# Three stage buffers and five x slots in a triangular multiplication

**Trace summary.** The page is one execution under the profiler, slowest core; times in us unless marked ns, Lnnn a source line. Parts: engine busy times, 40 slices in busy tenths (PEclk is TensorE's granted clock), DMA queues, the critical chain, the costliest instruction groups (busy, mean ns, idle before and its releaser), DMA issues.

```text
span 835.5 us, 14288 instructions; the slowest of 8 cores (819.1 to 835.5 us)
## 1 busy us (share of the span) xinstructions
PE 781.7 (94%) x5760; PEld 741.0 (89%) x5760; DVE 484.1 (58%) x1456; ACT 182.5 (22%) x394; POOL 142.6 (17%) x66
## 2 busy tenths in 40 slices
PE   4998999998999999999999999998869999999993
PEld 4998999998999998999989999888868788888882
DVE  0665676674767755776766641001000688888887
ACT  0000000000000000000000001000011499999996
POOL 0000000000000000000000000000000088888885
PEclk9899999999999999999999999999998999999997
DMA  7999999589999699997899999999997145555423
GB/s 178 310 282 295 320 314 316 184 241 288 317 321 333 204 243 309 313 314 248 237 292 314 290 285 348 340 342 340 339 339 297 51 153 202 200 191 190 178 102 152
DMA packets 84114, 219.56 MB, mean 263 GB/s; under 512 B 4816, under 2 KB 54992, under 8 KB 75984
## 3 DMA queue, kind: packets, MB, share of 16 engines
q1 hardware_dynamic: 82608, 218.12, 80.6%
q10 hardware_dynamic: 1440, 0.53, 0.4%
HBM read 151.52 MB, written 67.11 MB: 262 GB/s over the span
## 4 chain that ended last, share of the span: by engine, by line
PE 56%; DMA 22%; ACT 16%; issue 3%; DVE 2%; ACTq 0%; DVEq 0%
PE banks L406 34%; PE banks L146 13%; DMA ring<-ab_scratch 12%; ACT o_t L554 10%; PE banks L449 6%; DMA x_piece<-in_x_cols 5%; ACT x_t L540 5%; DMA ab_scratch<-stage 3%; DMA bias_ab<-in_L_conv_ba 2%; ACT gate L537 1%; DMA w_ab<-in_L_conv_Wb 1%; PE banks L435 1%; PE banks L489 1%; DVE resident L579 0%; DVE o_t L763 0%
## 5 line engine op out<-in xcount | busy, mean ns | idle before, releaser
L406 PE MATMUL banks<-w_ab,x_piece 128*128 128x128 f32 x3072 | 374.7, 281 | 21.1 <-DMA x_piece<-in_x_cols 6.9
L406 PEld LDWEIGHTS banks<-w_ab,x_piece 128*128 128x128 f32 x3072 | 364.3, 198 | 23.1 <-DMA x_piece<-in_x_cols 10.9
L579 DVE TENSOR_TENSOR resident<-banks,bias_ab 128x512 f32<-128x512 f32 x192 | 132.2, 688 | 172.4 <-DMA ab_scratch<-stage 76.8
L782 POOL TENSOR_TENSOR o_t<-o_t,gamma_b 128x1024 f32<-128x1024 f32 x30 | 71.0, 2365 | 682.0 <-ACT o_t L554 682.0
L449 PE MATMUL banks<-ring 128*128 128x256 f32 x512 | 134.1, 418 | 15.7 <-DMA ring<-ab_scratch 15.7
L449 PEld LDWEIGHTS banks<-ring 128*128 128x128 f32 x512 | 126.1, 335 | 23.7 <-DMA ring<-ab_scratch 21.7
L146 PE MATMUL banks<-resident 128*128 128x128 f32 x1024 | 132.5, 276 | 0.7 <-DVE stage L579 0.5
L146 PEld LDWEIGHTS banks<-resident 128*128 128x128 f32 x1024 | 123.3, 192 | 1.8 <-DVE stage L579 0.7
L525 ACT ACT_TABLE_LOAD x1 | 1.3, 1283 | 512.3 <-PE banks L449 512.3
L554 ACT ACTIVATE o_t<-banks,shift,scale 128x128 f32<-128x128 f32 x256 | 95.5, 459 | 1.3 <-DVE shift L704 1.2
L579 DVE TENSOR_TENSOR stage<-banks,bias_ab 128x512 f32<-128x512 f32 x128 | 86.9, 679 | 0.0
(11 more groups left out here) (28 smaller groups left out, 299.7 us busy)
## 6 DMA issues: line engine op xcount, KB each, us to landing
x_piece<-in_x_cols SPq DMA_DIRECT2D x160, 512.0 KB, 11.2
ab_scratch<-stage SPq DMA_DIRECT2D x48, 1024.0 KB, 11.7
ring<-ab_scratch SPq DMA_DIRECT2D x32, 1536.0 KB, 18.9
x_t<-in_x_tokens SPq DMA_DIRECT2D x16, 1024.0 KB, 5.9
out_dram<-o_t SPq DMA_DIRECT2D x15, 1024.0 KB, 3.9
out_dram<-o_t SPq DMA_DIRECT2D x4, 256.0 KB, 2.3
w_ab<-in_L_conv_Wb ACTq DMA_DIRECT2D x1, 64.0 KB, 5.9
bias_ab<-in_L_conv_bb ACTq DMA_DIRECT2D x1, 64.0 KB, 9.9
```

The costliest lines, as they stand in the source:

```text
L406: last = nc.tensor.matmul(c.ps_ab[:, step % PSUM_SLOTS, i, :], c.x_piece[:, (piece + 1) % X_SLOTS, i, :], c.w_ab[:, P:2 * P] if is_b else ...
L579: return nc.vector.tensor_tensor(out, products_of, bias, ALU.add)
L782: nc.gpsimd.tensor_tensor(tiles, tiles, by_row(c.gamma_b, rows), ALU.mult).then_inc(scaled, 1)
```

**Old kernel.**

- time, median of 3 runs: 829.73 us (829.12 to 856.11)
- the profiled execution's own time: 837.41 us
- its span on the slowest core: 835.5 us
- TensorE busy: 781.7 us (94%)
- VectorE busy: 484.1 us (58%)
- ScalarE busy: 182.5 us (22%)
- mean of all DMA over the span: 263 GB/s

**Task.**

```python
a = x @ Wa + ba                                  # x is [512, 512, 128]
b = x @ Wb + bb
g = sigmoid(x @ Wg + bg)
update = einsum('jic,jkc->ikc', a, b)            # per channel c, summed over the 512 rows j
x = x + (g * update) @ Wo + bo
out = (x - mean(x)) * rsqrt(var(x) + 1e-5) * gamma + beta   # over the 128 channels
```

**Modification.** A third stage buffer takes the bytes of two x slots. The pieces go to slots from 0 on instead of from 1 on, and the first three ring loads wait for other steps and stores, since other buffers now lie under them.

```diff
-X_SLOTS = 7
-STAGES = 2
+X_SLOTS = 5
+STAGES = 3
...
-                sp.dma_start(c.x_piece[:, (piece + 1) % X_SLOTS].rearrange("p i j -> p (i j)"),
-                             x_cols[piece]).then_inc(piece_in[(piece + 1) % X_SLOTS], 16)
+                sp.dma_start(c.x_piece[:, piece % X_SLOTS].rearrange("p i j -> p (i j)"),
+                             x_cols[piece]).then_inc(piece_in[piece % X_SLOTS], 16)
...
-            sp.wait_ge(projected, PROJECTED - 4)
+            sp.wait_ge(projected, PROJECTED - 2)
             stored_tiles(sp, 1)
             load_part(0)
-            sp.wait_ge(projected, PROJECTED - 1)
+            sp.wait_ge(projected, PROJECTED)
+            sp.wait_ge(stored[0], 16 * (len(jobs) // STAGES))
             stored_tiles(sp, 2)
             load_part(1)
             store_block(len(jobs) - 1)
-            sp.wait_ge(projected, PROJECTED)
-            sp.wait_ge(stored[0], 16 * (len(jobs) // STAGES))
+            sp.wait_ge(stored[1], 16 * (len(jobs) // STAGES))
             stored_tiles(sp, 3)
             load_part(2)
```

More of the change, by code:

```diff
@@ L400, in _ @@
                     piece = first_piece[n] + s
-                    pe.wait_ge(piece_in[(piece + 1) % X_SLOTS], 16 * (piece // X_SLOTS + 1))
+                    pe.wait_ge(piece_in[piece % X_SLOTS], 16 * (piece // X_SLOTS + 1))
                     if step >= PSUM_SLOTS:
@@ L406, in _ @@
                         last = nc.tensor.matmul(c.ps_ab[:, step % PSUM_SLOTS, i, :],
-                                                c.x_piece[:, (piece + 1) % X_SLOTS, i, :],
+                                                c.x_piece[:, piece % X_SLOTS, i, :],
                                                 c.w_ab[:, P:2 * P] if is_b else c.w_ab[:, 0:P],
```

**After the run.** The kernel now needs 2.4% more time.

The changed kernel is slower: the ratio to the kernel before is 1.0236, with a 95% interval of 1.0151 to 1.032, which is 849.3 us on the scale of the 829.73 us before (12.5 to 26.6 us more). Both plain medians of the comparison lie near 857 us, since several executions of either kernel had a die at a lower granted clock; the ratio leaves those out, and the rest took 846.2 to 852.1 us against 829.1 and 829.7.

The account below looks back on a forecast made before the run. In the projection, TensorE was taken to set the time where x pieces arrive early enough, the DMA queue elsewhere. 829.7 - 7 + 14 + 1.5 gave about 838 us, 8 times in 10 between 826 and 856 us.

Parts of the forecast that it names:

- the price of the slots: Projection stage: two x pieces less fetched ahead, 1 MB at 284 GB/s, cost 3.5 us per row tile, 14 us in all.
- The gain of the stage buffer: Projection stage: a third stage buffer removes about 7 us of TensorE's waits for the evacuation, not VectorE's 77 us.
- The seam to the ring products: End of the projection: the first two ring loads start two steps and one step later, costing 1 to 2 us.
- DMA engines that idle more during a pair of jobs that shares four pieces: Job pairs: one slot left to fetch ahead, so DMA engines, 88% busy there, idle more and fall further behind next.
- the lead of four steps: Plain projection steps: five slots ask for a piece 7.1 us ahead, seven gave 10.6; median landing 11.2 us.
- The other way out: Projection loads: fewer in flight land sooner, 7.1 us suffices, only the stage gain stays: 826 us; no separate chance given.

Follow-up runs that it names:

- the kernel with moved places: Against the seven-slot, three-stage kernel whose last b block overwrites the one before: five x slots, first ring load waiting two steps longer; ratio to the kernel before 1.0254.

**Why the prediction fell short.**

**What caused the outcome.** The two lost x slots made the kernel slower. With three stage buffers throughout, seven slots gave a ratio to the kernel before of 0.9926, six 1.0067 and five 1.0254: the two slots cost 3.3%, 27.2 us on the scale of 829.7 (roughly 18 to 36 us, the two half intervals added in squares). The changed kernel itself, at 1.0236, lies 25.7 us above the seven-slot one. With two stage buffers, five slots gave 1.0148, and that interval, 0.9984 to 1.0313, is too wide to tell whether the slots cost less there. No other part of the change was seen to cost time.

**The failed step: the price of the slots.** The prediction counted two pieces less, 1 MB at 284 GB/s, as 3.5 us for each of four row tiles, 14 us. That term measured 27.2 us.

The direction and the place were right. A job that shares nothing with another and has no resident products beside it takes 7.1 us and moves four pieces and one store, 3.1 MB, which would need 443 GB/s; over the 10 us in which the changed kernel ran into its stall, with the DMA engines full (1.01), the core moved 333 GB/s. Two such jobs, 6 and 7, stand in a row, so pieces fetched before them carry them; beyond the four pieces that a pair holds, the slots had room for three, and now for one. In the second to fourth row tile the DMA engines, full in both kernels, had to move 6.1 MB in these two jobs against 4.7 before, and the jobs took 18.9 us against 16.1.

The size was wrong, and the traces show a part of why. In the second to fourth row tile the mean core lost 3.7 us a tile against the kernel with seven slots and three stages, close to the 3.5 forecast. The first row tile lost 5.9 us (117.4 against 111.5 us). There no resident products run beside the first jobs, so more of them are plain, and jobs 2 and 4 were late as well (8.8 and 8.3 us against 7.3 and 7.2). In a second trace with five slots and three stages, that of the kernel with moved places, the first tile lost 9.6 us and the others 4.2 us each. In all the last projection matmul came 16.9 us later in the mean of the cores in the one trace (483.9 us against 467.0) and 22.0 us in the other (489.0), and 20.8 us later on the latest core in both.

The sum also priced only the missing bytes. Of the 16.9 us, some 12 are longer waits for x; the rest, 4.7 us, is time in which TensorE was busy with the same number of matmuls (455.0 us against 450.3 with seven slots, at a mean granted clock of 0.989 against 0.994; 457.8 us at 0.982 in the other trace). The prediction had no term for that. What the traces don't show of the 27.2 us lies within its interval.

On the rate, the Trainium skill (DMA: Bandwidth & Descriptors, section Bandwidth) says that when both cores of an HBM domain stream, each gets about 358 GB/s. The 333 GB/s over those 10 us lie under it, and single windows of 4 us in the same trace went up to 403 GB/s, above it. Whether the other core of the domain streamed in those microseconds isn't shown.

**The gain of the stage buffer, forecast at 7 us.** It held where the slots were kept: seven slots with three stages gained 6.1 us (1.9 to 10.5), far from the 76.8 us that VectorE had waited, most of which TensorE never waited for. That the size came near is in part luck. Of the 7.3 us counted, 3.8 us stood ahead of the first store, behind the load of the bias, where no stage buffer helps. In their place went waits that were not counted: the resident products of TensorE waited for VectorE's late sums, 3.8 us in the mean of the eight cores and nothing on the slowest, and the waits for x grew by 3.7 us. In the changed kernel that gain was not there to be had: with five slots and only two stages TensorE waited for VectorE in the projection only once, at the start. VectorE itself waited for stores only 11.7 to 16.1 us there, on the four cores at a mean clock of 0.98 and above. The two terms were added as if independent, and they are not.

**The seam to the ring products, whose first loads wait longer, forecast at 1 to 2 us.** It cost nothing: the first ring matmul starts 7.4 us after the start of the last projection matmul in both kernels.

**DMA engines that idle more during a pair of jobs that shares four pieces.** They do, but this is the smaller share of what is not fetched. In the first job of the first pair they were 42% busy after and 49% before (mean of the cores, second to fourth row tile), and over both pairs 0.3 MB less came in. In jobs 0 and 1, ahead of the pairs, it was 0.9 MB less, with the DMA engines 86% busy against 99%. When the second job of a pair read other data, so that the shared pieces were free after the first, the mean core's x waits went from 19.3 to 15.6 us, and two executions lay about 0.6% above the kernel before, where the change lies 2.4% above it. So the pairs are a part of the loss; whether they or the lead of four steps in the other jobs are the larger part stays open.

**The other way out, that fewer loads in flight land soon enough.** Half of it came true: the median landing fell from 11.2 to 8.0 us. It is still over the 7.1 us that four plain steps take, the time for which a piece is asked ahead.

The sum with measured terms is 829.7 - 6.1 + 27.2 = 850.8 us, with nothing for the seam; the ratio of the change itself gives 849.3 us. The forecast was 838 us.

**What to carry to other kernels.**

When two kinds of buffer share bytes, price each by what the bottleneck engine waits for, not by the longest wait in the profile: 76.8 us of VectorE's waiting were worth 6 us, and 6.9 us of TensorE's waiting grew to 23.7. Read the waits of every core: one that the slowest core lacked was part of the gain. A prefetch depth is not spare because its waits are short; those slots may be a bank that carries a stretch in which demand exceeds what the DMA engines move, and each slot taken from it is then paid in every such stretch. The Trainium skill has the rule to double-buffer for performance, so that DMA overlaps with compute (Trainium Kernel Development and Optimization, section Best Practices). No run here has fewer than two of either buffer. Beyond two, the worth of one more differed by buffer: a third stage buffer gave 0.7% with seven x slots, and with three stages a seventh and a sixth x slot gave 1.4% and 1.9%.

**What the runs showed of the hardware.**

The median landing of a piece followed the number of x slots: 11.5, 10.1 and 7.9 us with seven, six and five, three stage buffers each. A shorter landing was no sign of a better supplied engine; TensorE waited longest where it was shortest.

TensorE's clock fell after one stall and not after another of about the same length. On core 5 of the kernel before, it stood still for 2.74 us within the first of these windows and then ran at a mean granted clock of 0.59, between the two levels of 1.2 and 2.4 GHz: 24 matmuls in 4 us instead of 38.

```profile
308.00:312.00 4.00, 1.26 (x11) 1.07 (x10) 2.32 (x4) 0.00 (x0) 0.00 (x0) 0.98 1.01 307
312.00:316.00 4.00, 4.00 (x24) 4.00 (x24) 2.18 (x5) 0.00 (x0) 0.00 (x0) 0.59 0.94 284
316.00:320.00 4.00, 4.00 (x38) 4.00 (x37) 0.47 (x1) 0.00 (x0) 0.00 (x0) 1.00 1.08 350
```

On core 5 after the change, the stall of 2.58 us left the clock at 1.00:

```profile
318.00:322.00 4.00, 1.42 (x13) 1.23 (x13) 1.53 (x3) 0.00 (x0) 0.00 (x0) 1.00 1.00 327
322.00:326.00 4.00, 3.66 (x32) 3.39 (x30) 1.59 (x3) 0.00 (x0) 0.00 (x0) 1.00 0.94 263
```

So a stall may cost more than its own length, here by an estimate from these windows some 1.5 us (14 matmuls fewer at about 0.105 us each), and which stall does wasn't settled.
